# Head-by-head tiles with one head's Q, K and gates every four steps, LoRA products in the state's banks, x in halves

**Profiler page.** One profiled execution on the slowest core, in us unless ns is written; L12 is line 12 of the kernel. 1 busy time (PEld: TensorE's weight loads), 2 busy tenths in 40 slices (PEclk: granted clock), 3 DMA queues, 4 the chain that ended last, 5 costly groups with the idle time before them and its releaser, 6 DMA issues.

```text
span 2251.9 us, 32049 instructions; the slowest of 8 cores (2230.0 to 2251.9 us)
## 1 busy us (share of the span) xinstructions
PE 2084.3 (93%) x9776; PEld 916.3 (41%) x9776; DVE 878.8 (39%) x1432; ACT 779.2 (35%) x1252; POOL 536.6 (24%) x738
## 2 busy tenths in 40 slices
PE   6989889887898989988979999999999999999997
PEld 2434334343343433333334444444444444444443
DVE  3567757644564655645540013221132220222202
ACT  4454535447565564654304040210402103031030
POOL 3212213131221312212254005004050140502300
PEclk9999989999999999999999999999999999999999
DMA  9935345363441524417590543706336073460613
GB/s 153 166 115 132 120 101 150 104 176 98 128 142 50 167 83 118 147 50 222 160 278 1 160 121 78 203 2 175 105 93 187 14 174 94 112 168 28 172 36 122
DMA packets 185765, 276.04 MB, mean 123 GB/s; under 512 B 111233, under 2 KB 127746, under 8 KB 182514
## 3 DMA queue, kind: packets, MB, share of 16 engines
q1 hardware_dynamic: 181730, 252.77, 39.4%
q0 software_dynamic: 3872, 21.20, 6.0%
HBM read 215.44 MB, written 54.53 MB: 120 GB/s over the span
## 4 chain that ended last, share of the span: by engine, by line
PE 82%; ACT 5%; issue 4%; DVE 3%; DMA 3%; POOL 1%; SPq 1%; ACTq 0%; DVEq 0%; POOLq 0%
PE r L677 20%; PE r L525 9%; PE r L470 9%; PE r L632 9%; PE r L548 7%; PE o L655 7%; PE r L655 7%; PE pt L655 3%; PE psc L655 3%; PE o L579 2%; PE r L596 2%; ACT L736 1%; DVE mem L792 1%; DMA wfc_s<-mem 1%; PE o L584 1%
## 5 line engine op out<-in xcount | busy, mean ns | idle before, releaser
L775 ACT ACTIVATE mem<-r,cols 128x512 bf16<-128x512 f32 x256 | 198.9, 777 | 798.4 <-PE r L677 798.4
L677 PE MATMUL r<-mem,wts 128*128 128x512 bf16 x2048 | 443.5, 379 | 0.6 <-ACT mem L775 0.6
L525 PE MATMUL r<-wts,mem 128*128 128x512 bf16 x1024 | 268.2, 409 | 67.3 <-DVE mem L811 50.1
L677 PEld LDWEIGHTS r<-mem,wts 128*128 128x128 bf16 x2048 | 200.3, 98 | 242.4 <-issue 1.0
L548 PE MATMUL r<-wts,mem 128*128 128x512 bf16 x1024 | 252.4, 391 | 7.2 <-ACT mem L736 7.1
L470 PE MATMUL r<-mem,wts 128*128 128x512 bf16 x1024 | 238.6, 388 | 20.4 <-DVE mem L802 8.1
L416 POOL TENSOR_SCALAR lnc<-lnc 128x1 f32<-128x1 f32 x64 | 33.5, 523 | 855.6 <-DVE lnc L919 855.6
L632 PE MATMUL r<-wts,mem 128*128 128x512 bf16 x1024 | 224.2, 381 | 14.0 <-DVE mem L938 14.0
L401 POOL TENSOR_SCALAR cols<-cols 128x1 f32<-128x1 f32 x128 | 28.5, 223 | 779.3 <-ACT mem L743 779.3
L655 PE MATMUL o<-mem 128*128 128x512 bf16 x704 | 209.9, 379 | 0.8 <-DVE mem L956 0.8
L655 PE MATMUL r<-mem 128*128 128x512 bf16 x704 | 209.8, 379 | 0.8 <-DVE mem L956 0.8
(11 more groups left out here) (82 smaller groups left out, 2147.1 us busy)
## 6 DMA issues: line engine op xcount, KB each, us to landing
mem<-wpj_s SPq DMA_DIRECT2D x128, 512.0 KB, 4.1
mem<-WfcT SPq DMA_DIRECT2D x64, 512.0 KB, 4.5
mem<-WpjT SPq DMA_DIRECT2D x64, 512.0 KB, 4.3
og_s<-mem SPq DMA_DIRECT2D x128, 128.0 KB, 4.4
mem<-xin SPq DMA_DIRECT2D x32, 512.0 KB, 6.0
y<-mem SPq DMA_DIRECT2D x32, 512.0 KB, 4.8
mem<-Wo SPq DMA_DIRECT2D x16, 512.0 KB, 4.8
wfc_s<-mem SPq DMA_DIRECT2D x32, 256.0 KB, 2.3
```

Source lines behind the costliest of these rows:

```text
L525: mm = e.matmul(out=R[0][:], lhsT=x0[:, k * 512 + c * 128:k * 512 + (c + 1) * 128], rhs=wv[:, h * 4096 + k * 512:h * 4096 + (k + 1) * 512] ...
L677: mm = e.matmul(out=R[o % 2][:], lhsT=wfc[:, o * 1024 + k * 128:o * 1024 + (k + 1) * 128], rhs=x1T[:, k * 512:(k + 1) * 512], start=(k == ...
L775: e.activation(out=h1[:, o * 512:(o + 1) * 512], in_=R[o % 2][:], func=AF.Gelu, scale=col(C_SF), bias=col(C_BFC + o)).then_inc(s["ac_h"], 1)
```

**Timings so far.**

- time, median of 3: 2251.97 us
- profiled execution: time, span of the slowest core: 2253.48 us, 2251.9 us
- span of the other cores: 2230.0 to 2247.7 us
- TensorE (PE) matmuls busy: 2084.3 us, 93%
- VectorE (DVE) busy: 878.8 us, 39%
- ScalarE (ACT) busy: 779.2 us, 35%
- GpSimd (POOL) busy: 536.6 us, 24%
- chain that ended last: PE, ACT, DVE, DMA: 82%, 5%, 3%, 3%

**Task.**

```python
q, k, v = heads(h @ Wq), heads(h @ Wk), heads(h @ Wv)      # 4 heads, dk 256, dv 512
gk = heads(log_sigmoid(h @ Wgk1 @ Wgk2 + bgk2) / 16)
# per chunk: b = cumsum(gk)
o = tril(q*exp(b)*s @ (k*exp(-b)).T) @ v + (q*exp(b)*s) @ S
S = S * exp(b_last) + (k*exp(b_last - b)).T @ v
o = rms(o) * g_norm_w * silu(h @ Wg)
x = layernorm(x + o @ Wo)
Wq8 = fake_quant(W)                                          # W_fc and W_proj, 8 bits, one scale each
f = gelu(x @ W_fc8.T + b_fc + 2 * (x @ A_fc.T) @ B_fc.T)     # 1024 -> 4096
f = f @ W_proj8.T + b_proj + 2 * (f @ A_proj.T) @ B_proj.T   # 4096 -> 1024
y = layernorm(x + f)                                         # x [16, 2048, 1024]
```

**Modification.** Every tile runs head by head. From step 25 on, one head's Q and K of the next tile are made in every fourth step, with the following head's gate in the same step. LoRA products go to R2 and R3 between V and G, both halves merged at the start of VectorE's step; the K evictions come before the gate scan. Piece steps are dealt anew, and half of the x loads for the handover are issued earlier.

```diff
-    t, i = g // 16, g % 16
-    if t == 0:
-        return t, i % 4, i // 4
-    return t, i // 4, i % 4
+    return g // 16, g % 4, g // 4 % 4
...
-    if t == 0:
-        return g - 1
-    if t == 1 and c == 0:
-        return 4 * h + 3
-    return g - 4
+    return g - 1 if c else g - 13
...
+T1_AT = {12: 1, 22: 2}
+QK_AT = {2: 1, 6: 2, 10: 3, 14: 4, 17: 5, 20: 6, 23: 7}
+for _t in range(2, NT):
     for _h in range(4):
-        GK_AT[16 * _t - 4 + _h] = 4 * _t + _h
-        QK_AT[16 * _t - 3 + _h] = 4 * _t + _h
+        QK_AT[16 * _t + 4 * _h - 7] = 4 * _t + _h
+    if _t > 2:
+        T1_AT[16 * _t - 12] = _t
+
+GK_AT = {a: q + 1 for a, q in QK_AT.items() if q + 1 < 4 * NT and q != 3}
+GK_AT[13] = 4
...
+    free = [g for g in range(NS) if g not in T1_AT and g != 13]
+    for p in range(P_QF, P_END):
+        out[free[p - P_END]].append(p)
+    first = min(g for g in out if out[g])
-    for g in range(10, NS):
-        top = P_QF if g < NS // 2 else P_END
-        for _ in range(3 if g < NS // 2 and g % 16 >= 12 else 1):
-            if p < top:
+    for g in range(10, first):
+        for _ in range(3 if g in QK_AT else 2 if g % 4 == 0 else 1):
+            if p < P_QF:
                 out[g].append(p)
                 p += 1
-    assert p == P_END and out[NS // 2] == [P_QF]
+    assert p == P_QF
...
+def quantised(g):
+
+    return next((p for p in PIECES[g] if p >= P_QF), None)
...
-                if g == 116:
+                if g == 119:
-                if g == 118:
+                if g == 114:
+                    e.wait_ge(s["pe_g"], 112)
+                    load_x(1, 0)
+                    load_x(1, 1)
+                if g == 122:
+                    e.wait_ge(s["pe_o"], 120)
+                    e.wait_ge(s["gp_ks"], 120)
+                    load_x(0, 0)
+                    load_x(0, 2)
+                if g == 120:
...
-            for j in range(4):
-                load_x(0, j)
+            load_x(0, 1)
+            load_x(0, 3)
...
-            for j in range(4):
-                load_x(1, j)
+            load_x(1, 2)
+            load_x(1, 3)
...
-                        mm = e.matmul(out=R[hf][:, (k % 4) * 128:(k % 4 + 1) * 128],
+                        mm = e.matmul(out=R[2 + hf][:, (k % 4) * 128:(k % 4 + 1) * 128],
...
-                    mm = e.matmul(out=R[hf][:], lhsT=lor[32:48, k * 128:(k + 1) * 128],
+                    mm = e.matmul(out=R[2 + hf][:], lhsT=lor[32:48, k * 128:(k + 1) * 128],
...
                     t, c, h = tch(g)
                     x0 = xT[t % 2]
                     if qk_last:
                         e.wait_ge(s["ve_q"], 4 * nq - 1)
-                    elif lo_last:
-                        e.wait_ge(s["ve_mg"], 2 * nl - 1)
                     else:
                         e.wait_ge(s["ac_v"], g)
...
                     if g in GK_AT and g not in QK_AT:
                         for oo in range(2):
-                            if g > 0:
-                                e.wait_ge(s["ve_st"], 2 * z + 1 + oo)
+                            e.wait_ge(s["ve_st"], 2 * z + 1 + oo)
+                            gate(GK_AT[g], oo)
+                    if pq is not None:
+                        for hf in range(2):
+                            if u in GK_AT:
+                                e.wait_ge(s["ac_e"], 2 * GK_AT[u] + hf + 1)
                             else:
-                                e.wait_ge(s["ac_e"], 3 + oo)
-                            gate(GK_AT[g], oo)
+                                e.wait_ge(s["ve_st"], 2 * z + 1 + hf)
+                            lora(pq, hf)
                     if qk_last:
                         e.wait_ge(s["ve_q"], 4 * nq)
-                    elif lo_last:
-                        e.wait_ge(s["ve_mg"], 2 * nl)
                     else:
                         e.wait_ge(s["ac_g"], g)
...
-                    if lo_now:
-                        e.wait_ge(s["ac_v"], g + 1)
-                        lora(PIECES[g][0], 0)
-                if 0 <= u < NS:
...
                     for d in range(2):
-                        if g in GK_AT and g not in QK_AT:
+                        if pq is not None:
+                            e.wait_ge(s["ve_mg"], 2 * (pq - P_QF) + d + 1)
+                        elif g in GK_AT and g not in QK_AT:
                             e.wait_ge(s["ac_e"], 2 * GK_AT[g] + d + 1)
                         elif g in T1_AT and d == 0:
                             e.wait_ge(s["ve_t1"], T1_AT[g] + 1)
-                        elif u in GK_AT and (u in QK_AT or u == 0):
+                        elif u in GK_AT and u in QK_AT:
                             e.wait_ge(s["ac_e"], 2 * GK_AT[u] + d + 1)
+                        elif u == 0:
+                            e.wait_ge(s["ac_e"], 3 + d)
                         else:
                             e.wait_ge(s["ve_st"], 2 * u - 1 + d)
                         e.matmul(out=R[2 + d][:], lhsT=kt[u % 2][:, d * 128:(d + 1) * 128], rhs=vt[u % 3],
                                  start=True, stop=True).then_inc(s["pe_kv"], 1)
-                if lo_now:
-                    e.wait_ge(s["ac_g"], g + 1)
-                    lora(PIECES[g][0], 1)
...
-                        if i < 2 and lo_now:
-                            e.wait_ge(s["ve_mg"], 2 * (PIECES[g][0] - P_QF) + 1 + i)
-                        elif i < 2:
+                        if i < 2:
                             e.wait_ge(s["ac_v" if i == 0 else "ac_g"], g + 1)
...
-                if u in GK_AT:
-                    gate_out(GK_AT[u], (0,))
                 if g < NS:
                     e.wait_ge(s["pe_v"], g + 1)
                     if g >= 3:
                         e.wait_ge(s["pe_kv"], 2 * (g - 3) + 2)
                     e.activation(out=vt[g % 3], in_=R[0][:], func=AF.Copy, bias=0.0).then_inc(s["ac_v"], 1)
                 if u in GK_AT:
-                    gate_out(GK_AT[u], (1,))
...
-                if g in GK_AT and g in QK_AT:
-                    gate_in(GK_AT[g])
...
+                if g in GK_AT and g in QK_AT:
+                    gate_in(GK_AT[g])
...
-                                       op0=ALU.subtract, in1=R[hf][:], op1=ALU.add).then_inc(s["ve_mg"], 1)
+                                       op0=ALU.subtract, in1=R[2 + hf][:], op1=ALU.add).then_inc(s["ve_mg"], 1)
...
+                if quantised(g) is not None:
+                    merge(quantised(g), 0)
+                    merge(quantised(g), 1)
...
-                if g >= NS // 2 and g < NS:
-                    merge(PIECES[g][0], 0)
...
-                if g >= NS // 2 and g < NS:
-                    merge(PIECES[g][0], 1)
...
                 if g in QK_AT:
+                    k_out(QK_AT[g])
                     if g in GK_AT:
                         scan(GK_AT[g])
-                    k_out(QK_AT[g])
```

More of the change, by code:

```diff
@@ L58, in before @@
         return None
-    if t == 0:
-        return g - 1
-    if t == 1 and c == 0:
-        return 4 * h + 3
-    return g - 4
[L67 to L70, removed]
-    for _h in range(4):
-        GK_AT[16 * _t - 4 + _h] = 4 * _t + _h
-        QK_AT[16 * _t - 3 + _h] = 4 * _t + _h
+    return g - 1 if c else g - 13
+T1_AT = {12: 1, 22: 2}
+QK_AT = {2: 1, 6: 2, 10: 3, 14: 4, 17: 5, 20: 6, 23: 7}
+for _t in range(2, NT):
+    for _h in range(4):
+        QK_AT[16 * _t + 4 * _h - 7] = 4 * _t + _h
[3 more added lines that the diff above has]
+GK_AT[13] = 4
 P_AMP, P_WO, P_BF, P_BP, P_QF, P_QP, P_END = 32, 64, 80, 84, 85, 117, 149
@@ L93 @@
 STEP_OF = {p: g for g in PIECES for p in PIECES[g]}
-def quant_before(g):
-    return sum(1 for p in range(P_QF, P_END) if STEP_OF[p] < g)
+def quantised(g):
+    return next((p for p in PIECES[g] if p >= P_QF), None)
 def qk_before(g):
@@ L505, in _ @@
             e.wait_ge(s["const"], 64)
-            for g in range(NS + 2):
+            for g in range(NS + 1):
                 u, z = g - 1, g - 2
[L509 to L512, removed]
+                nq = qk_before(g)
+                qk_last = g == 0 or u in QK_AT
+                pq = quantised(g)
                 if g < NS:
@@ L566, in _ @@
                     mm.then_inc(s["pe_kt"], 1)
-                    if lo_now:
-                        e.wait_ge(s["ac_v"], g + 1)
-                        lora(PIECES[g][0], 0)
-                if 0 <= u < NS:
+                if u >= 0:
                     tu, cu, hu = tch(u)
@@ L622, in out_proj @@
                     elif t == 0:
-                        e.wait_ge(s["ve_mg"], 127 + i)
                         e.wait_ge(s["ac_v" if i == 0 else "ac_g"], NS)
@@ L695, in gate_in, with gate_out @@
                     e.activation(out=sp[oo], in_=sp[oo], func=AF.Ln, bias=1.0).then_inc(s["ac_l"], 1)
-            def gate_out(q, oos):
-                for oo in oos:
+            def gate_out(q):
+                for oo in range(2):
                     o = 2 * (q % 4) + oo
@@ L705, in gate_out @@
                     if q >= 8:
```

(12 more changed lines are left out.)

**Outcome.** The edit saved 4.8% of the run time.

The changed kernel takes 2143.77 us (median) against 2251.57 us for the kernel before in the same runs: 0.9518 of the time, 95% interval 0.9499 to 0.9536, so 108 us less. One of the four executions of the changed kernel fell in the chip's slower state (2381.91 us, one die at a granted clock of 0.87); the ratio goes by the other three, whose median is 2143.18 us. The forecast was 2160 us, range 2105 to 2210.

What follows compares the result with a forecast made beforehand. TensorE was taken to bound the attention half, where the change acts. From 2252 us, minus 67 (waits), minus 28 (clock), plus 14 (new delays) gave 2171, leaned down to 2160 us, range 2105 to 2210.

Steps and rivals of the forecast that it cites:

- one main cause: Attention half: VectorE runs the next head's gate scan ahead of both K evictions, so V waits 21 times, 50.1 us.
- V's wait for the K eviction, 50 us: V projection after a Q/K step: with the scan behind the K evictions, nearly all of the 50 us should go.
- LoRA products out of the banks of V, G, Q and K: Attention: LoRA matmuls' 9.2 us wait for the G eviction counted as 9, V's 15.9 us for a late merge as 8.
- Clock, 28 us: Attention's two stretches: granted clock rises from 0.96 and 0.95 to 0.99, worth 37 us, counted as 28.
- Half a microsecond in each of 28 steps: Q/K steps feeding later heads: exponentials between V and G evictions, and scan and merges crowding VectorE, cost 14 us.
- A lean of 11 us: Forecast lowered from 2171 to 2160 us because small waits of Q/K for V and G should shrink too.
- The x loads: Handover: earlier x loads touch only the small handover; no size given.
- The way to end slower: Freed wait returns before G, state or scores, about 5 us in 28 steps, no clock regained: 2325 us; slower, chance 0.05.
- the forecast of waits: Attention: TensorE waits of 50 + 9 + 8 = 67 us removed, 14 us added, lean for small Q/K waits.

**Why the prediction was right.**

The prediction named one main cause, and it is the one that the runs show: VectorE now evicts K, that is, reads it out of its bank so that the V projection may write there, ahead of the next head's gate scan (the running sum of the gates). With the scan alone put back first, the changed kernel took 2245.74 us, so that 102 of the 108 us were lost. That is more than the wait was worth before the change: with the scan first the changed kernel's V waits 82.2 us in 28 steps, the old kernel's 50.1 us in 21. And the gain needs the move of the LoRA products. The same order put into the kernel before, with both halves of a gate's exponentials behind the V eviction as the change has them, took 2235.87 us, only 15 us less. With scan and LoRA products as changed and the old order of steps it took 2155.67 us, 96 us less.

- **V's wait for the K eviction, 50 us, nearly all gone.** Right in the changed kernel: V does not wait for the K eviction at any time. The prediction also saw that both halves of a gate's exponentials would come to stand between the V and G evictions. What it did not see is how its terms hang together. In the kernel before, ScalarE did half of these exponentials while V waited; with the order changed all of them and a table load come before the G eviction. Where LoRA products and the next Q still used G's bank, TensorE waited 49.7 us for the G eviction instead of 18.8. Undone one at a time the parts cost 102 us (scan), 47 us (LoRA) and 12 us (order): 161 us, more than the 108 that they bring together.
- **LoRA products out of the banks of V, G, Q and K: 9 us of waits for the G eviction and 8 us for late merges, 17 us.** Mis-sized. With the LoRA products put back the changed kernel took 2191.23 us, 47 us more. The waits for the G eviction were two rows, 9.2 and 5.8 us, and the prediction took one. The 8 us for the merge (VectorE adds the LoRA product to a weight piece) did not come: TensorE waits 15.6 us for it, after 15.9. And the prediction missed that the two products, moved side by side, shorten a step that has them from 5.65 to 5.39 us with no wait involved, an estimated 17 us in 64 steps: ahead of a 16-row product a 128-row group took 0.1 us longer to the next start. The Trainium skill, TensorEngine Tiling (Array Packing), Key Properties, says that a change of tiling mode drains TensorE. The 0.1 us would fit that, but no run here shows whether a 16-row product changes the mode.
- **Clock, 28 us.** About right. TensorE's busy time in attention fell by 48 us, from 934.9 to 887.4; less the 17 us of LoRA order that leaves 31 us, while the granted clock rose from 0.95 to 0.98. The lower level followed such waits often, not always: before the change, after one wait of 2.49 us a V projection took 3.44 us at 1.2 GHz, where the next one, after 2.50 us, took 1.89 us at 2.4 GHz.
- **Half a microsecond in each of 28 steps, 14 us of new waits.** Right in sum, not in place. G waits for the eviction of the G before it 10.4 us, where it was 7.1 us. The other rows that are new or longer are waits of one or two times, the longest of a gate for the state (6.4 us, where it was 3.1) and of the state for a gate (3.8 us). Together they add some 15 us.
- **A lean of 11 us, because small waits of Q and K should shrink.** They shrank by 15: behind the first 60 us the waits of Q and K for the V, G and Q evictions fell from 17.2 us (7.5, 3.8 and 5.9) to 1.9 us.
- **The x loads.** As forecast, the handover hardly moved: from the first out-projection to the end it is 1140.4 us, after 1141.9.
- **The way to end slower** was that the freed wait returns in front of G, the state or the scores at twice its size in 28 steps. On the changed kernel it did not. On the kernel before, with scan and exponentials moved, it returned in part, in front of LoRA products and Q, up to 3.2 us at a time, and the clock did not recover (0.95).

So the mechanism and the sum came out right: 2171 us, with the lean 2160, against 2143.77. TensorE's idle time in attention fell from 115.1 to 50.6 us, 64 us, and the forecast of waits was 67 - 14 + 11 = 64. That these agree so closely is in part luck: the merge's 8 us did not come, and the G eviction and Q and K gave some 10 us more than counted. The step that had no term at all is the order of the LoRA products; its estimated 17 us are about the 16 us by which the forecast is short.

**What to carry to other kernels.**

A wait of the bottleneck engine can hide work of another engine: before counting it as gain, follow what that engine still has to do before the next bank is free. Here evictions ahead of the scan were worth 15 us in the old kernel, with the exponentials moved along, and 102 us in the new one, where LoRA products no longer share G's bank and no Q follows at once. Small-row matmuls were better side by side: two in one stretch instead of two made a step 0.26 us shorter.

**What the runs showed of the hardware that was not expected.**

Waits of about 2.6 us, in 27 of 128 steps, and one of 11.5 us went with a granted clock of 0.94 over the whole attention half and 42 us more busy time for the same matmuls (the changed kernel with the scan first, against the scan last at 0.98).

A transposing load takes SyncE's queue far longer than a plain transfer. In the changed kernel each of the 32 that read the attention output back took 3.6 us of the queue in the median, where a plain store of a merged piece took 0.33 us. At the handover four of them held the queue for 22.88 us, the first alone for 12.9 us, while a 4 MB load issued just before was still under way (it landed after 16.3 us):

```profile
938.78 0.32 SPq L303 DMA_DIRECT2D wts<-wo_s  x1
939.43 0.32 SPq L254 DMA_DIRECT2D wpj_s<-mem  x1
...
944.27 22.88 SPq L258 DMA_TRANSPOSE mem<-og_s  x4
967.26 0.50 SPq L254 DMA_DIRECT2D wpj_s<-mem  x1
```

VectorE's merges waited for two stores:

```profile
955.93 1.28 DVE L848 SCALAR_TENSOR_TENSOR mem<-mem,r 128x512 bf16<-128x512 f32 x2 [6.98 <-DMA wpj_s<-mem]
...
971.21 1.28 DVE L848 SCALAR_TENSOR_TENSOR mem<-mem,r 128x512 bf16<-128x512 f32 x2 [11.38 <-DMA wpj_s<-mem]
```

and TensorE for the merges:

```profile
956.77 1.18 PE L604 MATMUL r<-mem 128*128 128x512 bf16 x2 [5.40 <-DVE mem L848]
...
972.04 1.18 PE L604 MATMUL r<-mem 128*128 128x512 bf16 x2 [7.10 <-DVE mem L848]
```

The two stores were late in different ways. The first was issued at 939.43 us, behind the 4 MB load and ahead of the transposes, and landed after 16.3 us, where the other stores between 930 and 985 us took 2.3 to 7.8. The second was issued only at 967.26 us, behind the transposes, and landed after 3.8 us. The two waits of TensorE are 12.5 us of the 15.6 us of merge waits, and V behind each took 3.62 and 3.21 us instead of 1.89. Before the change the four transposes held the queue for 18.92 us, behind the same 4 MB load, and the two longest such waits were 5.84 and 3.07 us. All this is read from the order in the queue and the times to landing. No run took the load or the transposes away, so which of them made the first store late stays open.
